# A time-mix and MLP block on eight cores: two additions given to accumulating transfers, three steps reordered

## The chip, the cores and the metric

The kernel runs on the eight cores of one Trainium2 chip. Each core takes two of the 16 sequences and works alone; nothing is exchanged. The time is that of the slowest core, in microseconds (us) on the device. Five engines work side by side in each core, each with its own queue of instructions, run in order: TensorE (PE in the profile; its weight loads are PEld), VectorE (DVE), ScalarE (ACT), GpSimd (POOL) and SyncE (SP), which here only issues transfers. They wait for each other by semaphores.

## The reference, cut to what matters

```python
xn = layernorm(x)                                    # x: (16, 512, 256)
# attention branch (RWKV-6 time mix); xx is the previous token minus this one
xxx = xn + xx * time_maa_x
m = tanh(xxx @ time_maa_w1) -> five parts, each @ its time_maa_w2   # mw, mk, mv, mr, mg
xf = xn + xx * (time_maa_f + mf)                     # for f in w, k, v, r, g
r, k, v = xr @ W_r, xk @ W_k, xv @ W_v
g = silu(xg @ W_g)
w = time_decay + tanh(xw @ time_decay_w1) @ time_decay_w2
# per head of 16, over the 512 tokens:
#   y_t = r_t (S + u k_t v_t);  S = S * exp(-exp(w_t)) + k_t v_t
y = groupnorm_per_head(wkv6(r, k, v, w, time_faaaa)) * ln_gamma + ln_beta
a = (y * g) @ W_o
# MLP branch on the same xn
z = layernorm(xn) * ln_gamma2 + ln_beta2
b = xn + 0.5 * (silu(z @ dequant(fc1) + fc1_bias) @ dequant(fc2) + fc2_bias)
out = xn + a + b
# dequant(q) = (q - 128) * scale, the scale per group of 128 rows and column
```

## The kernel before

All is float32. A core's two sequences are cut into four **units** of 256 tokens, 0 to 3; units 0 and 1 are the halves of the first sequence. Most tiles hold channels on the 128 partitions (two channel tiles, `CT`) and the 256 tokens of a unit along the free axis.

For each unit the same steps run, spread over the engines:

- `normalise` (ScalarE) writes the normalised tokens, `xn_turn` (TensorE) transposes them, `xn` (ScalarE) copies them to `xnT`; `shift` and `mix_rank` (VectorE) make the difference `xx` and the input `xxx` of the mixes.
- `rank`, `mixes` (TensorE) give the mixes V, W, K, R; ScalarE's `mix` copies each to `mixed[f]` with its bias; VectorE's `scale_mix` (L1171) multiplies it by `xx`, and then `xnT` is added. For units 0 and 1 VectorE does that addition too (`add_early`, L1176). For units 2 and 3 GpSimd does it with a transfer inside SBUF that adds while it writes (`add_xn`, L434, 256 KB each). Consumers wait with `mixed_up`, on the semaphore of the one or the other.
- `project` (TensorE) multiplies a mixed input by its weights. W goes through `decay_rank` (tile `td`, tanh on ScalarE) and `decay_out`, which fills two tiles: `dw`, the decay, and `mg`, the gate's mix. ScalarE's `decays` takes two exponentials of `dw`; `mix(n, G_)` copies `mg`, VectorE scales and adds it, and only then can G be projected.
- ScalarE's `keys` and `receptances` copy k and r out. VectorE's `levels` then forms products of r, k and the decays over pairs, fours and eights of tokens (for TensorE's `scores`, for the state within blocks of 8 tokens), and the decays of a whole block, which ScalarE's `grows` spreads into `grow`.
- TensorE's `keys_by_token`, `values_by_token` and `rises` make what each block adds to the state. ScalarE's `odd_rises` and VectorE's `even_rises` write it into `start`, one stripe of four after the other; VectorE's `scan` (L1284) runs the recurrence over the blocks, `times_r` (L1294, four pieces a unit) multiplies the states by r, and TensorE's `sum_y` sums them into y. `inside_first` and `inside_last` (VectorE) add the part within blocks.
- The MLP: `second_norm`, `z_turn`, `z`, `split_z`, then `mlp_in` in three products of high and low parts; `mlp_silu` (ScalarE); the output accumulates `mlp_products` (fc2, L655) and `mix_products` (W_o, L661) in one tile. `group_var`, `inverse`, `deviation`, `group_rstd`, `group_norm` and `gate` (VectorE, L1333 and L1341) make the gated y that `mix_products` needs.
- The weights of the MLP are dequantised once, on VectorE: `scale_fc1` (L1129), rounded by ScalarE (L1005) and split by `split_fc1` (L1135); `scale_fc2` (L1140).

The order of work is written out by hand at the end of each engine's block; units overlap, so that in the loop over `s` unit `s` is in its state part, unit `s + 1` in its projections and unit `s - 1` in its output. TensorE's results go to a ring of seven PSUM banks. The list `tiles()` gives the order in which tiles take banks, and `bank_free` makes TensorE wait until the tile seven places earlier has been copied out.

Of the kernel before, what the change touches and what calls it, by code (L numbers as in the profile page):

```python
# [60 lines left out]
def tiles():  # L61

    def of(u, *names):
        return [(name, u) for name in names]

    last = UNITS - 1
    order = of(0, "xn", "w1", *MIXES, "v", "td") + of(1, "xn") + of(0, "k", "mg", "dw", "r")
    order += of(1, "w1") + of(0, "g") + of(1, *MIXES) + of(2, "xn") + of(0, *SCORES, "kt", "vt", "z")
    order += of(1, "v", "td") + of(0, *RISES) + of(1, "k", "mg", "dw", "r")
    order += of(0, FCS[0]) + of(1, "g") + of(0, *FCS[1:3]) + of(2, "w1") + of(0, FCS[3]) + of(1, "z", *SCORES)  # L70
    for s in range(1, last):
        n, q = s + 1, s - 1
        order += of(s, "kt", "vt") + of(n, *MIXES) + of(s, FCS[0]) + of(q, "var") + of(s, FCS[1], *RISES, FCS[2])
        if n < last:
            order += of(n + 1, "xn")
        order += of(s, FCS[3]) + of(n, "v", "td", "k") + of(q, "rstd") + of(n, "mg", "dw", "r", "g")
        order += of(q, *OUTS) + of(n, "z")
        if n < last:
            order += of(n + 1, "w1")
        order += of(n, *SCORES)  # L80
    s, q = last, last - 1
    order += of(s, "kt", "vt", FCS[0]) + of(q, "var") + of(s, *RISES, *FCS[1:]) + of(q, "rstd")
    return order + of(q, *OUTS) + of(s, "var", "rstd")
# [23 lines left out]
def time_mix_and_mlp(nc, x, vectors, time_maa_w1, time_maa_w2, decay_w1, decay_w2, w_proj, w_o,  # L107
                     fc1_q, fc1_s, fc2_q, fc2_s, fc2_b, out):
    ctx = ExitStack()
    with ctx:  # L110
# [212 lines left out]
        def mixed_up(eng, n, f):  # L323

            if f == G_:
                eng.wait_ge(g_mixed, n + 1)
            elif n < 2:
                eng.wait_ge(mix_ready, n * (COUNT - 1) + order(f))
            else:
                eng.wait_ge(mix_added[f], (n - 1) * 16)  # L330

        block = ctx.enter_context(nc.Block())

# [56 lines left out]
        def _(pool):  # L390
# [57 lines left out]
                last = nc.gpsimd.tensor_copy(gather[:, i, i * HT:(i + 1) * HT], same_head[:])  # L448
            last.then_inc(gathers_ready, 1)
            layer_norms(2)  # L450
            for n in range(2, UNITS):
                for f in MIX_ORDER[:-1]:
                    add_xn(n, f)

        @block.tensor
        def _(pe):
# [25 lines left out]
            def xn_turn(n):  # L482
                pe.wait_ge(norm_ready, n + 1)
                transpose_in("xn", n, xn_tok)
# [51 lines left out]
            def project(n, f, name):  # L536

                mixed_up(pe, n, f)
                if n == 0:
                    pe.wait_ge(proj_loaded[WEIGHT_OF[f]], 16)  # L540
                    if f == V_:
                        pe.wait_ge(wv_centred, 1)
                w = wp_sb[WEIGHT_OF[f]]
                fill(name, n, [p for a in range(CT) for p in sum_of(half(a), [
                    (w[:, c, half_w(a)], mixed[f][:, c]) for c in range(CT)])])
# [160 lines left out]
            project(0, V_, "v")  # L706
            decay_rank(0)
            xn_turn(1)
            project(0, K_, "k")
            decay_out(0)  # L710
            project(0, R_, "r")
            rank(1)
            project(0, G_, "g")
# [83 lines left out]
        def _(act):  # L797
# [93 lines left out]
            def receptances(n):  # L891
                filled("r", n)
                if n >= 2:
                    act.wait_ge(z_done, (n - 1) * GROUPS)
                activation(rk[n % 2][:, 0], pair("r", n), ACT.Copy).then_inc(act_drained, 1)
# [96 lines left out]
            values(0)  # L992
            decay_rank(0)
            xn(1)
            keys(0)
            mix(0, G_)
            decays(0)
            receptances(0)
            rank(1)
            normalise(2)  # L1000
# [7 lines left out]
            keys_by_token(0)  # L1008
            values_by_token(0)
            z(0)  # L1010
            grows(0)

            values(1)
            decay_rank(1)
            odd_rises(0)
            keys(1)
            mix(1, G_)
            decays(1)
# [63 lines left out]
        def _(dve):  # L1082
# [300 lines left out]
            scale_mix(0, G_)  # L1383
            add_early(0, G_)
            carry_over(0)
            levels(0)
            scale_fc1()
            scale_mix(1, V_)
            add_early(1, V_)
            scale_mix(1, W_)  # L1390
            add_early(1, W_)
            inside_first(0)
            for f in MIX_ORDER[2:-1]:
                scale_mix(1, f)
                add_early(1, f)
            split_fc1()
            split_z(0)
            even_rises(0)
# [13 lines left out]
            for s in range(1, UNITS - 1):  # L1412
                n, q = s + 1, s - 1
                inside_first(s)
                if s == 1:
                    y_out(q)
                inside_last(s)
                for f in MIX_ORDER[:-1]:
                    scale_mix(n, f)
                inverse(q)  # L1420
                even_rises(s)
                scan(s)
                for g in range(GROUPS):
                    times_r(s, g)
                scale_mix(n, G_)
                add_early(n, G_)
                group_norm(q)
                gate(q)
                carry_over(s + 1)
                if s == 1:  # L1430
                    scale_fc2()
                if n + 1 < UNITS:
                    shift(n + 1)
                    mix_rank(n + 1)
                levels(n)
                y_out(s)
                residual(q)
                add_out(q)
                split_z(n)
# [70 lines left out]
```

## Time and profile before

| | |
|---|---|
| time, median of 3 runs | 196.11 us (195.37 to 196.39) |
| the profiled execution's own time | 195.79 us |
| its span, slowest core (core 0) | 194.0 us |
| spans of the eight cores | 190.0 to 194.0 us |
| PE busy | 170.8 us, 88% |
| DVE busy | 156.1 us, 80% |
| ACT busy | 113.9 us, 59% |
| POOL busy | 27.1 us, 14% |

The span runs from the first to the last instruction of a core. Busy shares are means over stages with different limits: near the start all weights arrive, from about 25 us to 75 us units 0 and 1 run with the MLP's weights being prepared, then the loop runs over two turns and the last unit is finished alone. A time in a row is in us from the start of the span.

### The profile page before, as it was taken

The page shows a single profiled execution, that of the slowest core. Times are in us where ns is not written, and L with a number is a line of the kernel's source. Part 1 is how long each engine was busy: PE and PEld are TensorE (multiplying, and loading weights), DVE is VectorE, ACT ScalarE, POOL GpSimd, SP SyncE. Part 2 cuts the span into 40 slices and gives each one's busy share as a digit, 9 for nine tenths or more (in the row PEclk, how much of TensorE's full clock was granted, in tenths as well). Part 3 has the DMA queues.
Part 4 walks back from the last instruction along what each step waited for, and adds up shares of the span by engine and source line. Part 5 has one row for each costly group of instructions (what it writes and reads, how often), then busy time and mean ns, then how long its engine had stood idle before and what let it go on. Part 6 is the DMA issues. An engine that isn't in the chain of part 4 may idle for free. (4 is left out here: it accounts for less than half of the span.)

```text
span 194.0 us, 4026 instructions; the slowest of 8 cores (190.0 to 194.0 us)
## 1 busy us (share of the span) xinstructions
PE 170.8 (88%) x1602; PEld 128.0 (66%) x1602; DVE 156.1 (80%) x264; ACT 113.9 (59%) x229; POOL 27.1 (14%) x63
## 2 busy tenths in 40 slices
PE   7656999399699299997969999997999999999994
PEld 6435685367686067975547769865587699675972
DVE  4379879999999998699999549799997299994512
ACT  3326598799955619887860149986861379910100
POOL 2559640000000000810000000900000000000000
PEclk9975998889999958999997999999999999999999
DMA  4899980000000000590000010680000100000101
GB/s 114 226 275 322 310 234 0 2 3 0 3 0 0 0 3 0 81 140 3 0 0 2 0 59 0 94 129 0 0 0 0 57 0 3 0 3 0 58 1 54
DMA packets 8435, 10.57 MB, mean 54 GB/s; under 512 B 896, under 2 KB 7904, under 8 KB 8160
## 3 DMA queue, kind: packets, MB, share of 16 engines
q1 hardware_dynamic: 6240, 8.21, 14.6%
q0 software_dynamic: 2176, 2.10, 7.6%
q8 instruction: 13, 0.21, 0.4%
q14 instruction: 6, 0.05, 0.1%
HBM read 7.16 MB, written 1.05 MB: 42 GB/s over the span
## 5 line engine op out<-in xcount | busy, mean ns | idle before, releaser
L1294 DVE TENSOR_TENSOR z_buf<-start,rk 128x2048 f32<-128x2048 f32 x16 | 35.8, 2286 | 0.1
L655 PE MATMUL ring<-fc_sb,y 128*128 128x256 f32 x128 | 31.2, 399 | 1.9 <-DVE fc_sb L1140 1.9
L655 PEld LDWEIGHTS ring<-fc_sb,y 128*128 128x128 f32 x128 | 24.9, 199 | 7.4 <-issue 3.9
L626 PE MATMUL y_ps<-z_buf,gather 128*32 128x256 f32 x256 | 18.7, 413 | 4.9 <-DVE z_buf L1294 4.9
L434 POOL DMA_DIRECT2D mixed<-xnT x8 | 10.0, 1983 | 89.4 <-DVE mixed L1171 89.4
L462 PE MATMUL ring<-hT_hi,fc_hi 128*128 128x256 f32 x64 | 19.4, 303 | 0.0
L462 PE MATMUL ring<-hT_lo,fc_hi 128*128 128x256 f32 x64 | 18.0, 282 | 0.0
L462 PE MATMUL ring<-hT_hi,fc_lo 128*128 128x256 f32 x64 | 18.0, 281 | 0.0
L854 ACT ACTIVATE mixed<-ring,vec 128x256 f32<-128x256 f32 x40 | 15.6, 499 | 1.7 <-PE ring L502 1.7
L626 PEld LDWEIGHTS y_ps<-z_buf,gather 128*32 128x32 f32 x256 | 7.0, 115 | 14.0 <-DVE z_buf L1294 7.2
L969 ACT ACTIVATE y<-ring,vec 128x256 f32<-128x256 f32 x32 | 13.3, 499 | 4.4 <-PE ring L462 4.4
L1171 DVE TENSOR_TENSOR mixed<-mixed,xx 128x512 f32<-128x512 f32 x20 | 13.5, 687 | 2.8 <-ACT mixed L854 2.7
L462 PEld LDWEIGHTS ring<-hT_hi,fc_hi 128*128 128x128 f32 x64 | 12.1, 189 | 2.2 <-issue 1.7
L462 PEld LDWEIGHTS ring<-hT_lo,fc_hi 128*128 128x128 f32 x64 | 12.1, 189 | 0.1
L462 PEld LDWEIGHTS ring<-hT_hi,fc_lo 128*128 128x128 f32 x64 | 12.0, 188 | 0.0
L462 PE MATMUL ring<-mixed,wv_sb 128*128 128x256 f32 x32 | 9.8, 459 | 2.4 <-DVE mixed L1176 2.4
L557 PE MATMUL ring<-e,head_ones 128*64 128x256 f32 (+2 forms) x64 | 9.7, 431 | 1.5 <-DVE e L1208 1.5
L1275 DVE SCALAR_TENSOR_TENSOR start<-ring,parity,start 128x128 f32<-128x128 f32 x32 | 8.6, 342 | 2.8 <-ACT start L926 2.7
L910 ACT ACTIVATE vx<-ring,here 128x512 f32<-128x512 f32 x16 | 9.7, 690 | 1.7 <-PE ring L581 1.7
L462 PEld LDWEIGHTS ring<-mixed,wv_sb 128*128 128x128 f32 x32 | 7.1, 232 | 4.2 <-DVE mixed L1176 3.1
L1284 DVE TENSOR_TENSOR_SCAN start<-grow,start 128x1056 f32<-128x1056 f32 x4 | 9.4, 2358 | 0.4
L462 PE MATMUL ring<-mixed,wg_sb 128*128 128x256 f32 x32 | 7.9, 390 | 1.5 <-DVE mixed L1176 1.5
(149 smaller groups left out, 357.1 us busy)
## 6 DMA issues: line engine op xcount, KB each, us to landing
mixed<-xnT POOLq DMA_DIRECT2D x8, 256.0 KB, 6.1
y<-fc_q SPq DMA_DIRECT2D x1, 1024.0 KB, 11.3
y<-fc_s SPq DMA_DIRECT2D x1, 1024.0 KB, 13.2
fc_sb<-fc_q SPq DMA_DIRECT2D x1, 1024.0 KB, 14.0
sc<-fc_s SPq DMA_DIRECT2D x1, 1024.0 KB, 12.8
out<-resid SPq DMA_DIRECT2D x3, 256.0 KB, 2.5
x_sb<-x SPq DMA_DIRECT2D x2, 256.0 KB, 3.6
x_sb<-x SPq DMA_DIRECT2D x1, 512.0 KB, 8.8
```

The source lines that it names most:

```text
L434: nc.gpsimd.dma_start(mixed[f][:, :, :], xnT[:, :, tok(n, 1)], accum_op=ALU.add).then_inc(mix_added[f], 16)
L462: last = nc.tensor.matmul(ring[0:rows, AT[name, u] % RING, part], w, m, start=start, stop=stop)
L557: last = nc.tensor.matmul(ring[rows, AT[name, n] % RING, at:at + width], head_ones[:], e[:, a], start=True, stop=True)
L626: last = nc.tensor.matmul(y_ps[rows, g // 2], gather[:, k], z[:, i * 2 + lo, a], start=(k == 0), stop=(k == STRIPES - 1))
L655: nc.tensor.matmul(out, y1[q % 2][:, f, t * P:(t + 1) * P], fc2_sb[:, f], start=(f == 0), stop=False)
L854: last = activation(mixed[f][:, a], pair(TILE_OF[f], n)[:, a], ACT.Identity, bias=vec[:, k:k + 1])
L910: last = activation(vx[:, i].rearrange("p t c -> p (t c)"), bank("vt", u), ACT.Copy, scale=here[:, i:i + 1])
L969: last = activation(y1[u % 2][:, f + k], pair(f"fc{f}", u)[:, k], ACT.Silu, bias=vec[:, FC1B + f + k:FC1B + f + k + 1])
L1171: tt(m, m, xx[n % 2][:, :, :], ALU.mult).then_inc(mix_scaled, 1)
L1275: last = nc.vector.scalar_tensor_tensor(s, own[:, :, t], parity[:, 0:1], s, ALU.mult, ALU.add)
L1284: nc.vector.tensor_tensor_scan(s, grow[:, :, :].rearrange("p l i -> p (l i)"), s, 0.0, ALU.mult, ALU.add).then_inc(scan_done, 1)
L1294: tt(z_of(u, g)[:, :, :, :], start[:, g * lanes:(g + 1) * lanes, 0:BLOCKS].unsqueeze(3).to_broadcast([P, lanes, BLOCKS, STEP]), rk[u % 2][ ...
```

## The change

Four edits, with the same arithmetic as before:

1. For unit 1, the additions of `xnT` to the mixes K and R go from VectorE (`add_early`) to GpSimd's accumulating transfers (`add_xn`), which stand in GpSimd's queue behind the last `layer_norms`. VectorE scales both ahead of `inside_first(0)`. Those who need the two mixes wait for the transfers.
2. For unit 0, `decay_out` stands ahead of K's projection on TensorE, and the gate's mix and the decays ahead of the keys on ScalarE; the list of tiles follows.
3. VectorE scales fc1 ahead of `levels(0)` instead of behind it, and in the first turn of the loop fc2 ahead of `group_norm(0)` and `gate(0)` instead of behind them and `carry_over`.
4. ScalarE's `grows(0)` moves from ahead of `values(1)` to behind `odd_rises(0)`.

```diff
     last = UNITS - 1
-    order = of(0, "xn", "w1", *MIXES, "v", "td") + of(1, "xn") + of(0, "k", "mg", "dw", "r")
+    order = of(0, "xn", "w1", *MIXES, "v", "td") + of(1, "xn") + of(0, "mg", "dw", "k", "r")
...
             if f == G_:
                 eng.wait_ge(g_mixed, n + 1)
-            elif n < 2:
+            elif n == 0 or n == 1 and f in (V_, W_):
                 eng.wait_ge(mix_ready, n * (COUNT - 1) + order(f))
             else:
-                eng.wait_ge(mix_added[f], (n - 1) * 16)
+                eng.wait_ge(mix_added[f], (n - (f in (V_, W_))) * 16)
...
             layer_norms(2)
+            for f in MIX_ORDER[2:-1]:
+                add_xn(1, f)
             for n in range(2, UNITS):
...
             xn_turn(1)
+            decay_out(0)
             project(0, K_, "k")
-            decay_out(0)
             project(0, R_, "r")
...
             xn(1)
-            keys(0)
             mix(0, G_)
             decays(0)
+            keys(0)
             receptances(0)
...
             z(0)
-            grows(0)
-
             values(1)
             decay_rank(1)
             odd_rises(0)
+            grows(0)
             keys(1)
...
             carry_over(0)
+            scale_fc1()
             levels(0)
-            scale_fc1()
             scale_mix(1, V_)
             add_early(1, V_)
             scale_mix(1, W_)
             add_early(1, W_)
-            inside_first(0)
             for f in MIX_ORDER[2:-1]:
                 scale_mix(1, f)
-                add_early(1, f)
+            inside_first(0)
             split_fc1()
...
                 add_early(n, G_)
+                if s == 1:
+                    scale_fc2()
                 group_norm(q)
                 gate(q)
                 carry_over(s + 1)
-                if s == 1:
-                    scale_fc2()
```

## Rows read from the trace of the kernel before

**Rows 1.** Spans of the cores, with the mean granted TensorE clock.

```profile
core 0: 194.0 us, clock 0.940
...
core 4: 192.1 us, clock 0.957
```

**Rows 2.** Core 0 by stretch: length, each engine's busy time, granted clock, DMA.

```profile
core 0: us, PE busy (x) PEld busy (x) DVE busy (x) ACT busy (x) POOL busy (x), PEclk, DMA share, GB/s
...
36.00:74.00 38.00, 31.04 (x328) 21.96 (x328) 37.15 (x54) 27.50 (x55) 0.00 (x0) 0.87 0.01 2
```

**Rows 3.** Timeline of VectorE, core 0; in brackets idle time before, and what ended it.

```profile
25.09 0.70 DVE L1171 TENSOR_TENSOR mixed<-mixed,xx 128x512 f32<-128x512 f32 x1 [1.58 <-ACT mixed L854]
...
26.96 0.69 DVE L1186 TENSOR_TENSOR e<-e,rk 128x512 f32<-128x512 f32 x1 [0.39 <-ACT rk L895]
...
32.71 2.28 DVE L1129 SCALAR_TENSOR_TENSOR y<-y,y 128x2048 f32<-128x2048 int32 x1
...
40.57 0.69 DVE L1171 TENSOR_TENSOR mixed<-mixed,xx 128x512 f32<-128x512 f32 x1
...
43.23 2.28 DVE L1135 TENSOR_TENSOR fc_lo<-y,fc_hi 128x2048 fp32r<-128x2048 f32 x1
...
46.03 2.15 DVE L1275 SCALAR_TENSOR_TENSOR start<-ring,parity,start 128x128 f32<-128x128 f32 x8
...
50.55 0.67 DVE L1171 TENSOR_TENSOR mixed<-mixed,xx 128x512 f32<-128x512 f32 x1
...
77.10 2.49 DVE L1171 TENSOR_TENSOR mixed<-mixed,xx 128x512 f32<-128x512 f32 x4
```

**Rows 4.** Around the fc2 weights: VectorE and TensorE of core 0, TensorE of core 4.

```profile
96.38 0.86 DVE L1333 SCALAR_TENSOR_TENSOR y_sb<-y_sb,vec,ring 128x256 f32<-128x256 f32 x2
...
98.11 2.26 DVE L1140 SCALAR_TENSOR_TENSOR fc_sb<-fc_sb,sc 128x2048 f32<-128x2048 int32 x1
...
100.63 5.38 PE L655 MATMUL ring<-fc_sb,y 128*128 128x256 f32 x16 [1.92 <-DVE fc_sb L1140]
...
100.14 3.69 PE L655 MATMUL ring<-fc_sb,y 128*128 128x256 f32 x16 [1.47 <-DVE fc_sb L1140]
```

**Rows 5.** Timeline of TensorE, core 0; L528 begins the pair's eight products.

```profile
21.07 1.89 PE L462 MATMUL ring<-mixed,wk_sb 128*128 128x256 f32 x8
22.89 0.48 PE L528 MATMUL ring<-tdh,w2g_sb 64*128 64x256 f32 x1
...
23.95 1.99 PE L462 MATMUL ring<-mixed,wr_sb 128*128 128x256 f32 x8
...
37.98 0.75 PE L478 MATMUL ring<-ident,z_tok 128*128 128x128 f32 x4 [2.94 <-ACT z_tok L819]
...
42.05 2.06 PE L598 MATMUL ring<-vx,kt_sb 32*32 32x128 f32 x128
```

**Rows 6.** Timeline of ScalarE, core 0.

```profile
20.69 0.39 ACT L859 ACTIVATE tdh<-ring 128x256 f32<-128x256 f32 x1 [0.43 <-PE ring L516]
...
35.03 1.91 ACT L1005 ACTIVATE fc_hi<-y 128x2048 fp32r<-128x2048 f32 x1 [1.99 <-DVE y L1129]
...
42.86 1.11 ACT L918 ACTIVATE grow<-d 128x1024 f32<-128x1024 f32 x1
...
44.55 1.72 ACT L926 ACTIVATE start<-ring,parity 128x256 f32<-128x256 f32 x4
...
47.28 0.91 ACT L854 ACTIVATE mixed<-ring,vec 128x256 f32<-128x256 f32 x2
```

**Rows 7.** Load of the fc1 scales: its issue, and us to landing.

```profile
8.08 0.87 SPq L364 DMA_DIRECT2D y<-fc_s  x1
...
y<-fc_s SPq DMA_DIRECT2D x1, 1024.0 KB, 13.2
```

**Rows 8.** GpSimd's accumulating transfers: the first issue, and the eight landings.

```profile
78.10 1.40 POOL L434 DMA_DIRECT2D mixed<-xnT  x1 [51.10 <-DVE mixed L1171]
...
DMA to landing us min/median/max: 4.4/6.1/7.4
```

**Rows 9.** TensorE of core 2: the V projection of unit 1.

```profile
38.40 3.62 PE L462 MATMUL ring<-mixed,wv_sb 128*128 128x256 f32 x8
```

## The prediction

> **What bounds the kernel now.** The spans come first: core 0 sets the time with 194.0 us at a granted clock of 0.940, core 4 is next with 192.1 [rows 1]. The profiled execution's own time is 195.79 us, so 1.8 us lie around the span. The median of the runs, 196.11, stands 0.3 us above it; the sum below is made against 195.79, and those 0.3 us are added at its end.
>
> Then the busy times by stretch: from 36 to 74 us VectorE works 37.15 of 38 us [rows 2]. Its timeline from 23 us on has two waits ahead of that stretch, 1.58 us for the gate mix that ScalarE writes and 0.39 us for r [rows 3]. So up to 74 us VectorE's queue sets the pace, and what is taken out of it there comes off the end, as long as nothing that it waits for becomes late. It then stands for TensorE's last y sum, but that sum's queue has itself waited for VectorE's z blocks, so it moves with them.
>
> From 74 us on I read TensorE's timeline. It waits 1.92 us at its first fc2 product until VectorE has scaled the fc2 weights (98.11, 2.26 us) [rows 4]. Its chain runs on from there to the rise products of the next unit, and those set VectorE's even rises; so a stall taken out at 98.7 us comes off the end too.
>
> **Decay's second product ahead of K.** On TensorE the decay and gate pair takes 1.06 us (22.89 to 23.95) and the K projection 1.82 (21.07 to 22.89) [rows 5]. The pair needs the tanh, which ends at 21.08 [rows 6]; so it can run from about 21.2 to 22.3, K to 24.1, and r's products, now done at 25.9, to 26.0. ScalarE then has the gate mix (0.9 us, as in unit 1 [rows 6]) at 23.3, well ahead of r. VectorE becomes free at 25.09 - 1.58 = 23.5 and finds the gate mix ready: the wait of 1.58 us goes. With the exponentials and K's copies moved ahead, r's copy is the next thing in ScalarE's queue when its products end, and is done by about 26.7 where VectorE gets it at 26.96 now [rows 3]. Nothing else of this reorder is on the path: the tiles that trade ring banks follow the unit's own mixes, which are read long before.
>
> **fc1 scaling ahead of the levels.** VectorE would reach the levels at 24.9, 1.8 us before r. The scaling of the fc1 weights (2.28 us [rows 3]) fills that: 24.9 to 27.15, with r there at 26.7; its data are there, the last of the two loads being issued at 8.08 and landing 13.2 us later [rows 7]. The 0.39 us wait goes too. The levels take 32.71 - 26.96 = 5.75 us and end at 32.9, where levels and scaling now end together at about 34.9: a gain of 1.58 + 0.39 = 2.0 us. The levels' operands for TensorE's scores come 0.2 us later than now, which is hidden: the queue behind them stands 2.94 us at the transpose of z, for ScalarE [rows 5]. That wait shrinks, too: ScalarE's rounding of the fc1 weights stood 1.99 us for the scaling [rows 6], which now ends at 27.15, so it starts at 33.04, and all behind it in ScalarE's and TensorE's queues (z transpose, V, decay rank, rises) moves 2.0 us forward. The rises, 42.05 to 44.1 now, come at 40.1 to 42.1.
>
> **K and R of unit 1 by accumulating transfers.** The four operations on them take VectorE 43.23 - 40.57 = 2.66 us; two scalings alone, by the four of the next unit that take 2.49 in a row, 1.25 [rows 3]. Gain 1.4 us, so VectorE comes to the even rises 2.0 + 1.4 = 3.4 us earlier, 42.6 instead of 46.03. Is everything there that it waits for? The odd rises on ScalarE can begin at 42.15, when TensorE's rises end, and take 1.72 for four stripes [rows 6], the first by 42.6: just in time. The growth factors (1.11 us), moved behind the odd rises, end at 44.8; VectorE asks for them at 44.8 for the scan. These two have no slack left; each 0.1 us of lateness costs 0.1.
>
> The transfers themselves: K is scaled by 36.3, GpSimd has been idle for long (51.10 us ahead of its first transfer of before [rows 8]) and nothing else is in its queue; with an allowance of 0.3 us K's is issued at 36.6. The eight transfers of before took 4.4 to 7.4 us to landing, median 6.1 [rows 8]. K lands at 41.0, 42.7 or 44.0. TensorE wants it at 42.1, and ScalarE's keys cannot run before the growth factors end at 44.8 anyway. What VectorE needs from it is the gate mix of unit 1, after the scan, at 50.55 - 3.4 = 47.15. The way there is K's projection (1.9), keys (1.0 between the end of the odd rises, 46.27, and the gate mix at 47.28; they overlap, I take 1.2) and the gate mix (0.9) [rows 5, 6]: 4.0 us, so K may land as late as 43.15 without cost. I take it between the shortest and the median, as only two transfers are in flight where there were four: no cost; the longest would cost 0.85. R is issued at most 1.4 us later, the length of such an issue [rows 8], and wanted behind K's projection and the decay pair at 45.1: with 6.1 it is there at 44.1. Behind TensorE's wait for K stand the decay pair, r, and fc1's first products; only the decay pair's gate half is soon asked for, and that is the way just priced. V and W keep their additions on VectorE. ScalarE's copy of a later normalised x also waits for these transfers, tens of us afterwards: nothing.
>
> The Trainium skill (SBUF — State Buffer, Who interferes with whom) says that GpSimd and VectorE lock a shared port pair, and that a transfer issued by GpSimd can be starved of descriptors by some VectorE operations. The issue of 1.40 us beside VectorE's scalings shows no such block [rows 3, 8]; by the rule it would go as in the second rival.
>
> From the scan on everything moves by 3.4 us. First term: **3.4 us**. If the early gate mix brought nothing it would be 1.4; it cannot be much above 3.4, since TensorE's rises come no earlier.
>
> **fc2 scaling ahead of group norm.** It starts at 96.38 instead of 98.11 and ends at 98.65; TensorE's queue arrives at 100.63 - 1.92 = 98.7 and doesn't stand. Gain 1.9 us. Group norm and gate (1.73 us) now end at 100.4 [rows 4]; the products that need them come behind 16 fc2 products, at 98.7 + 3.6 = 102.3. VectorE's work after the gate ends where it did. On core 0 those 16 products took 5.38 us, at a clock that fell behind the wait, on core 4 3.69 [rows 4]: without the wait, core 0 wins another 1.7. Second term: **1.9 us, and 1.7 more on core 0**.
>
> **Sum.** Core 0: 194.0 - 3.4 - 1.9 - 1.7 = 187.0. Core 4, which waited only 1.47 us there and then had no fall: 192.1 - 3.4 - 1.5 = 187.2. So the slowest core is at 187.2, the time 189.0, and with the 0.3 us between profile and median 189.3 us.
>
> **The rivals.** First, the clock takes part of it back (25%). On core 2 the V projection behind the same wait took 3.62 us [rows 9], where a projection of this size took 1.89 at K [rows 5]: the lower level of the clock. The rises stand behind it, and there is now no slack at the odd rises, so all 1.7 us would be lost: 191.0. A lone fall elsewhere on one of eight cores, as on core 0 at the fc2 products, costs the same. Against it: the idle time ahead of the z transpose shrinks from 2.94 to about 0.9 us.
>
> Second, K is late because its issue is held until the splitting of fc1 ends, at 42.0 (5%): by the shortest landing it comes at 46.4, 3.3 after 43.15, and the time is 192.6.
>
> Third, on the other side: K's transfer is slow in itself. Each us after 43.15 costs one; the gain of 6.8 us (196.1 to 189.3) is used up when K lands at 50, 13.4 us after its issue, and at 15 us the time is 197.7. For it: the longest of eight already took 1.7 times the shortest. Against it: nearly twice that longest would be needed, with fewer in flight. 3%.
>
> Fourth, the fc2 move does not do what it says (4%): TensorE stands for the gate instead. That needs 1.9 us of lateness in group norm before it begins; if the whole 1.9 and core 0's 1.7 stayed, core 0 would be at 190.6 and the time 192.7.
>
> Fifth, the reverse of the first (8%): a fall of the clock that the slowest core has elsewhere now does not come, and the time is 189.3 - 1.7 = 187.6.
>
> **How the numbers follow.** The forecast as worked out has 55%, its own range 188 to 190.7. The range of 187 to 193 takes in the first, second, fourth and fifth rivals. A change of 0.5%, 1 us, is about what a measurement here can tell from none: faster (under 195.1) holds all but the third rival and mistakes of several terms, 92%; within it 5%; slower 3%.
>
> **What would show it.** VectorE should start the gate mix of unit 0 at about 23.5, the levels at 27.2, the even rises at 42.6 and the gate mix of unit 1 at 47.2, with no wait above 0.3 us between; TensorE should stand about 0.9 us for the z transpose and not at all at its first fc2 product, near 95. Wrong would be: a wait of that second gate mix for ScalarE, K's projection starting after 43.2, even rises waiting for odd rises, or a wait ahead of the first product of fc2 or of the mixed values.

## The result, and the profile after

The changed kernel takes 189.45 us, the median of 4 runs (188.94 to 189.69); the kernel before took 196.01 us in 4 runs beside it. The ratio is 0.9665 with a 95% interval of 0.9632 to 0.9698: 6.6 us less. 189.3 us was forecast. The profiled execution's own time is 189.69 us and its longest span 187.9 us, so again 1.8 us lie around the span. Three of the kernels further down (K's transfer held, twice, and G by transfer) also had executions in which the cores of one die ran at a lower granted clock; their times and rows are those of undisturbed executions (one of the first, two of the second, five of the third) or of the undisturbed die.

Spans and granted clocks of the kernel after, four of its eight cores:

```profile
core 0: 187.9 us, clock 0.964
...
core 3: 185.4 us, clock 0.982
core 4: 185.6 us, clock 0.982
core 5: 187.0 us, clock 0.962
```

Core 0 still ends last, but the cores now fall into two groups: 2, 3, 4 and 7 end at 185.4 to 185.9, and 0, 1, 5 and 6 at 187.0 to 187.9, with the lower clocks. Against [rows 1] core 0 is 6.1 us shorter and core 4 6.5.

Core 0 by stretch, columns as in [rows 2]:

```profile
36.00:74.00 38.00, 32.58 (x363) 23.97 (x362) 37.46 (x56) 29.61 (x59) 2.65 (x2) 0.96 0.10 16
```

VectorE works 37.46 of these 38 us, where it worked 37.15: it is still the bound of the stretch. GpSimd's 2.65 us are the two new issues.

The timeline of VectorE, core 0, after, which answers to [rows 3] and to VectorE's part of [rows 4]:

```profile
24.06 0.69 DVE L1119 TENSOR_TENSOR xx<-xnT 128x512 f32<-128x512 f32 x1 [1.23 <-ACT xnT L832]
...
25.59 0.69 DVE L1172 TENSOR_TENSOR mixed<-mixed,xx 128x512 f32<-128x512 f32 x1
...
26.96 2.25 DVE L1130 SCALAR_TENSOR_TENSOR y<-y,y 128x2048 f32<-128x2048 int32 x1
...
29.13 0.68 DVE L1187 TENSOR_TENSOR e<-e,rk 128x512 f32<-128x512 f32 x1
...
37.52 1.28 DVE L1172 TENSOR_TENSOR mixed<-mixed,xx 128x512 f32<-128x512 f32 x2
...
44.52 2.15 DVE L1276 SCALAR_TENSOR_TENSOR start<-ring,parity,start 128x128 f32<-128x128 f32 x8
...
49.04 0.67 DVE L1172 TENSOR_TENSOR mixed<-mixed,xx 128x512 f32<-128x512 f32 x1
...
93.69 2.29 DVE L1141 SCALAR_TENSOR_TENSOR fc_sb<-fc_sb,sc 128x2048 f32<-128x2048 int32 x1
95.89 0.87 DVE L1334 SCALAR_TENSOR_TENSOR y_sb<-y_sb,vec,ring 128x256 f32<-128x256 f32 x2
```

The gate mix (25.59) has no bracket any more: the wait of 1.58 us is gone. The fc1 scaling (26.96) stands ahead of the levels (29.13), which wait for nothing. The two scalings of K and R (37.52) take 1.28 us. There is no wait at the even rises (44.52) nor at the gate mix of unit 1 (49.04). fc2 is scaled ahead of group norm (93.69).

Absolute times of core 0 are about 2 us later than forecast (25.59 for 23.5, 44.52 for 42.6), because it came late into the stretch. So stretches are compared from here on by the distance of two starts on the same core: **A**, from `xx` of unit 1 to the even rises of unit 0; **B**, from there to the first `times_r` of unit 0; **D**, from the scan of unit 1 to the first fc2 product; **E**, from there to the scan of unit 2; **S**, from the first scaled mix of unit 0 to `xx` of unit 1; **C**, from the levels to the scan of unit 1. All are read in the profiled execution, on all eight cores:

| stretch | before | after |
|---|---|---|
| A | 24.11 to 24.13 (core 2 24.72, core 6 22.69) | 20.44 to 20.49 |
| B | 5.83 | 5.83 |
| D | 16.79 | 15.08 |
| E | 25.04, core 0 26.72 | 25.03 |

A core that meets no delay ahead of A is close to the instants forecast. VectorE of core 3, after, at `xx` of unit 1 and at the even rises:

```profile
21.47 0.72 DVE L1119 TENSOR_TENSOR xx<-xnT 128x512 f32<-128x512 f32 x1
...
41.96 2.15 DVE L1276 SCALAR_TENSOR_TENSOR start<-ring,parity,start 128x128 f32<-128x128 f32 x8
```

The even rises were forecast at 42.6.

TensorE, core 0, after, for [rows 5] and the fc2 rows of [rows 4]:

```profile
17.08 3.78 PE L464 MATMUL ring<-mixed,wv_sb 128*128 128x256 f32 x8 [2.38 <-DVE mixed L1177]
20.79 0.69 PE L517 MATMUL ring<-mixed,dw_sb 128*64 128x256 f32 x1
...
38.02 0.66 PE L480 MATMUL ring<-ident,z_tok 128*128 128x128 f32 x4 [1.29 <-ACT z_tok L821]
38.60 1.96 PE L464 MATMUL ring<-mixed,wv_sb 128*128 128x256 f32 x8
...
41.68 1.90 PE L600 MATMUL ring<-vx,kt_sb 32*32 32x128 f32 x128
43.51 1.99 PE L464 MATMUL ring<-mixed,wk_sb 128*128 128x256 f32 x8
...
96.23 3.69 PE L657 MATMUL ring<-fc_sb,y 128*128 128x256 f32 x16 [0.21 <-DVE fc_sb L1141]
```

Three things are to be seen. The wait at the transpose of z fell from 2.94 to 1.29 us, and V behind it takes 1.96 us, at the higher of the clock's two levels; on core 2 of before it took 3.62 [rows 9]. K of unit 1 (43.51) follows the rises without a wait for its transfer. And at the first fc2 product 0.21 us are left of 1.92, and the 16 products take 3.69 us where they took 5.38. The first two rows show what kept core 0 back in S: V of unit 0 took 3.78 us, nearly twice 1.96, and the product behind it still 0.69. On cores 2 and 7 V took 3.63 us too, but the product behind it 0.43, and S is 7.4 there: the lower level cost time where it lasted beyond V.

ScalarE, core 0, after, for two of [rows 6]; the growth factors now follow the odd rises:

```profile
43.58 1.80 ACT L928 ACTIVATE start<-ring,parity 128x256 f32<-128x256 f32 x4
45.05 1.24 ACT L920 ACTIVATE grow<-d 128x1024 f32<-128x1024 f32 x1
```

GpSimd, core 0, after: the issue of K's transfer, then its kind, size and the us to landing:

```profile
38.52 1.40 POOL L434 DMA_DIRECT2D mixed<-xnT  x1 [8.32 <-DVE mixed L1172]
...
mixed<-xnT POOLq DMA_DIRECT2D x1, 256.0 KB, 4.1
```

K landed at 42.6, 4.1 us after its issue and 0.9 us before TensorE took it. The other new transfer, R's, took 5.2 us; those of before took 4.4 to 7.4 [rows 8]. The Trainium skill (SBUF — State Buffer, Who interferes with whom) describes how VectorE can hold off the descriptors of a transfer that GpSimd issues; this issue took 1.40 us beside VectorE's queue, as in [rows 8], and no run here shows such a block.

Where a span is long although its stretches A, B, D and E are as on all cores, the core either began late or the clock was at its lower level somewhere else. The first scaled mix starts at 14.1 to 15.6 us: VectorE's first work on x starts at 3.42 to 4.34 us, when x has landed, and 10.6 to 11.5 us go by from there. TensorE of core 5, after, behind the waits ahead of the last score and the y sum of unit 1:

```profile
61.21 1.08 PE L559 MATMUL ring<-e,head_ones 128*64 128x512 f32 x4 [1.48 <-DVE e L1209]
64.25 1.94 PE L628 MATMUL y_ps<-z_buf,gather 128*32 128x256 f32 x16 [1.96 <-DVE z_buf L1295]
...
68.87 1.75 PE L628 MATMUL y_ps<-z_buf,gather 128*32 128x256 f32 x16
```

And the same rows of core 3, after:

```profile
60.81 1.08 PE L559 MATMUL ring<-e,head_ones 128*64 128x512 f32 x4 [1.48 <-DVE e L1209]
63.85 1.39 PE L628 MATMUL y_ps<-z_buf,gather 128*32 128x256 f32 x16 [1.96 <-DVE z_buf L1295]
...
67.93 1.07 PE L628 MATMUL y_ps<-z_buf,gather 128*32 128x256 f32 x16
```

The waits are the same. Core 3's third y sum takes 1.39 us and its last 1.07, so the lower level is soon over; on core 5 it lasts through the last (1.75). That is 1.2 us in stretch C, on cores 5 and 6. On cores 0 and 1 the same 1.2 us stand in S: 8.5 to 8.6 us where the others have 7.2 to 7.4.

### The profile page after: what moved, and what is told of

Read it like the earlier page. It is cut to its first block and busy times, and to the rows that moved or that the text cites. A ratio compares the mean times of both kernels' runs of the same rounds, so it can differ in the third digit from the quotient of the medians.

```text
span 187.9 us, 4026 instructions; the slowest of 8 cores (185.4 to 187.9 us)
## 1 busy us (share of the span) xinstructions
PE 168.4 (90%) x1602; PEld 126.9 (68%) x1602; DVE 154.2 (82%) x262; ACT 113.7 (61%) x229; POOL 31.8 (17%) x65
## 3 DMA queue, kind: packets, MB, share of 16 engines
HBM read 7.16 MB, written 1.05 MB: 44 GB/s over the span
## 5 line engine op out<-in xcount | busy, mean ns | idle before, releaser
L657 PE MATMUL ring<-fc_sb,y 128*128 128x256 f32 x128 | 29.5, 383 | 0.2 <-DVE fc_sb L1141 0.2
L657 PEld LDWEIGHTS ring<-fc_sb,y 128*128 128x128 f32 x128 | 23.8, 190 | 5.2 <-issue 2.2
L434 POOL DMA_DIRECT2D mixed<-xnT x10 | 12.5, 1877 | 77.6 <-DVE mixed L1172 77.6
L628 PE MATMUL y_ps<-z_buf,gather 128*32 128x256 f32 x256 | 17.4, 389 | 4.8 <-DVE z_buf L1295 4.8
L663 PE MATMUL ring<-wo_sb,y_sb 128*128 128x256 f32 x32 | 8.3, 386 | 0.6 <-DVE y_sb L1327 0.6
```

Source lines behind the costliest of these rows:

```text
L434: nc.gpsimd.dma_start(mixed[f][:, :, :], xnT[:, :, tok(n, 1)], accum_op=ALU.add).then_inc(mix_added[f], 16)
L628: last = nc.tensor.matmul(y_ps[rows, g // 2], gather[:, k], z[:, i * 2 + lo, a], start=(k == 0), stop=(k == STRIPES - 1))
L657: nc.tensor.matmul(out, y1[q % 2][:, f, t * P:(t + 1) * P], fc2_sb[:, f], start=(f == 0), stop=False)
L663: last = nc.tensor.matmul(out, y_sb[q % 2][:, c, t * P:(t + 1) * P], wo_sb[:, c], start=False, stop=(c == CT - 1))
```

## The experiments

The theory is the prediction's sum: A shortens by the two waits and the two additions, D by the wait at fc2, and core 0's E by its lower clock. The rivals are that the clock makes or takes part of this, that K's transfer or the odd rises have no slack, and that one of the moves does nothing. Times are medians; "before" is the kernel before on the same chip (196.28 us for the first four kernels, 196.34 for the next four, 196.42 for the next three, 196.09 for the last).

### fc2 scaled behind the gate

```diff
-                if s == 1:
-                    scale_fc2()
                 group_norm(q)
                 gate(q)
                 carry_over(s + 1)
+                if s == 1:
+                    scale_fc2()
```

> The changed kernel with the fc2 scaling put back behind group norm, gate and carry-over. Theory A (VectorE's queue sets the pace up to 74 us, TensorE's from there): TensorE stands about 1.7 to 1.9 us at its first fc2 product on every core, and a core whose clock falls behind that wait loses up to 1.7 us more; so 189.45 + 1.7 = 191.2 us where no core falls, up to 192.9. Theory B (the gain came from TensorE's clock, which stayed at its higher level from 25 to 45 us, and the single VectorE and fc2 terms count little): under 190 us.

192.44 us, ratio 0.9823 (0.9792 to 0.9854). D is 16.79 on all eight cores, E 26.72 on cores 0, 1, 2 and 6 and 25.03 on the others. TensorE at the first fc2 product, core 0:

```profile
97.09 3.52 PE L657 MATMUL ring<-fc_sb,y 128*128 128x256 f32 x9 [1.92 <-DVE fc_sb L1141]
```

The same place on core 3:

```profile
96.26 3.69 PE L657 MATMUL ring<-fc_sb,y 128*128 128x256 f32 x16 [1.92 <-DVE fc_sb L1141]
```

The wait is back on every core, 1.92 us, and the lower clock behind it on four: on core 0 the first nine products took 3.52 us where core 3 did sixteen in 3.69. So the wait costs 1.71 us in D, and the fall 1.69 more on the cores that have it. Both terms of the sum are shown.

### K and R of unit 1 added by VectorE

```diff
-            elif n == 0 or n == 1 and f in (V_, W_):
+            elif n < 2:
...
-                eng.wait_ge(mix_added[f], (n - (f in (V_, W_))) * 16)
+                eng.wait_ge(mix_added[f], (n - 1) * 16)
...
-            for f in MIX_ORDER[2:-1]:
-                add_xn(1, f)
...
                 scale_mix(1, f)
+                add_early(1, f)
```

> The changed kernel with the additions for K and R of unit 1 back on VectorE, behind each scaling; everything else as changed, so the z transpose waits no longer than in the changed kernel. Theory A: two operations of 0.6 to 0.7 us more in VectorE's queue, even rises 1.4 us later counted from the levels, 190.9 us. Theory B: TensorE's clock stays up all the same, so 189.5 us.

190.42 us, ratio 0.9708 (0.9666 to 0.975). VectorE, core 3, `xx` of unit 1 and the even rises:

```profile
21.96 0.69 DVE L1117 TENSOR_TENSOR xx<-xnT 128x512 f32<-128x512 f32 x1 [0.17 <-ACT xnT L830]
...
43.87 2.15 DVE L1274 SCALAR_TENSOR_TENSOR start<-ring,parity,start 128x128 f32<-128x128 f32 x8
```

A is 21.91 here and 1.45 longer than after on every core: the two additions, forecast at 1.4, and nothing else. The median time rose by 1.0 us; single executions of this kernel lie 1.3 us apart. The granted clock from 25 to 50 us stays at 1.00, so the transfers do not buy it.

### Decay's second product behind K

```diff
-    order = ... + of(0, "mg", "dw", "k", "r")
+    order = ... + of(0, "k", "mg", "dw", "r")
...
-            decay_out(0)
             project(0, K_, "k")
+            decay_out(0)
...
+            keys(0)
             mix(0, G_)
             decays(0)
-            keys(0)
```

> The changed kernel with decay's second product back behind K's projection on TensorE, and the gate mix and decays behind the keys on ScalarE, with the old order of the bank tiles. Theory A: VectorE waits about 1.6 us for the gate mix of unit 0 again and the levels start 1.6 us later counted from xxx of unit 1, 191.0 us. Theory B: TensorE's clock is unchanged from 25 to 45 us, 189.5 us.

192.1 us, ratio 0.9793 (0.9754 to 0.9832). A is 22.12 (+1.66) on seven cores, and 20.71 (+0.25) on core 2. VectorE at the gate mix, core 0:

```profile
24.58 0.70 DVE L1172 TENSOR_TENSOR mixed<-mixed,xx 128x512 f32<-128x512 f32 x1 [1.58 <-ACT mixed L856]
```

The same on core 2:

```profile
23.01 0.69 DVE L1172 TENSOR_TENSOR mixed<-mixed,xx 128x512 f32<-128x512 f32 x1 [0.17 <-ACT mixed L856]
```

The move is worth 1.66 us on seven cores, where 1.58 was forecast. On core 2 there is almost no wait to remove, and its V of unit 0 took 1.99 us at a granted clock of 1.00 from 15 to 20 us, while core 0's took 3.52 at 0.66. In the kernel before the same holds: the wait is 1.55 to 1.58 us on the seven cores whose V took 2.42 to 3.78 us, and 0.16 on core 6, whose V took 1.99 and whose A is 22.69. So the wait of [rows 3] comes of the order together with a slow V ahead of it. This rests on cores that differ; no run held the clock up in the old order.

The median time rose by 2.7 us, more than the 1.6 expected. Cores 5 and 6, the slowest (190.8 us), lost most of the rest to the lower clock at three places: the products of the mixes (2.0 us instead of 1.15), S (8.6 to 8.7) and C (24.0).

### fc1 scaled behind the levels

```diff
-            scale_fc1()
             levels(0)
+            scale_fc1()
```

> The changed kernel with the fc1 scaling back behind the levels. Theory A: VectorE reaches the levels before r and waits 1.8 us, so the even rises come 1.8 us later: 191.2 us; the z transpose also stands longer (about 2.9 us instead of 1.3), as ScalarE's rounding waits for the scaling. Theory B: that longer wait brings the lower clock back between 35 and 45 us and with it most of the gain goes, 192 us or more.

192.44 us, ratio 0.9814 (0.9791 to 0.9836). A is 22.25 to 24.04, that is 1.8 to 3.6 us longer. VectorE, core 7, at the levels and the even rises:

```profile
26.04 0.69 DVE L1187 TENSOR_TENSOR e<-e,rk 128x512 f32<-128x512 f32 x1 [1.71 <-ACT rk L897]
...
45.36 2.16 DVE L1276 SCALAR_TENSOR_TENSOR start<-ring,parity,start 128x128 f32<-128x128 f32 x8 [1.64 <-ACT start L928]
```

TensorE, core 7:

```profile
37.05 1.12 PE L480 MATMUL ring<-ident,z_tok 128*128 128x128 f32 x4 [3.41 <-ACT z_tok L821]
37.95 3.62 PE L464 MATMUL ring<-mixed,wv_sb 128*128 128x256 f32 x8
```

Without the fc1 scaling in its place the gate wait turns into a wait for r of 1.71 us, so the two moves are one: each needs the other. The late scaling then brings the wait at the transpose of z to 3.41 us on all cores; on core 7 V runs at the lower level (3.62), the odd rises come late and the even rises wait 1.64 us. On core 0 V takes 1.97 us and only the 1.8 are lost; on the other seven it takes 2.98 to 3.62. That is the prediction's first rival, at the place it named, when the wait is long: it costs up to 1.8 us more.

### Growth factors ahead of the odd rises

```diff
             z(0)
+            grows(0)
             values(1)
             decay_rank(1)
             odd_rises(0)
-            grows(0)
```

> The changed kernel with ScalarE's growth factors back ahead of unit 1's values, so the odd rises start about 1.0 us later while VectorE's scan finds the factors early. By the prediction's sum (even rises have no slack) VectorE waits about 1.0 us at the even rises and the time is 190.3 us. By the trace of the changed kernel, where the odd rises start 0.9 us ahead of the even ones, about half a us is hidden: VectorE waits 0.4 to 0.6 us, 189.9 us. If growth factors and odd rises were both hidden: no wait and 189.45.

189.75 us, ratio 0.9676 (0.9653 to 0.9699): not told apart from the change in time. In the trace A is 0.70 us longer on five cores, 0.18 on core 2 and as after on cores 3 and 5. VectorE, core 0:

```profile
44.00 2.16 DVE L1276 SCALAR_TENSOR_TENSOR start<-ring,parity,start 128x128 f32<-128x128 f32 x8 [0.59 <-ACT start L928]
```

Putting 1.11 us of growth factors [rows 6] ahead of the odd rises costs 0.7 on five cores. So the odd rises had 0.4 us of slack there, not none. On cores 3 and 5, whose V of unit 0 took 1.99 us and whose TensorE did not stand at the transpose of z, all of it was hidden.

### K's transfer held until fc1 is split

```diff
+            pool.wait_ge(fc_ready, 1)
             for f in MIX_ORDER[2:-1]:
                 add_xn(1, f)
```

> The changed kernel with GpSimd waiting for the end of fc1's splitting before it issues the transfers for K and R, so K is issued about 5.6 us later and lands at about 48.2 us on core 0's clock instead of 42.6. The prediction's price: K may land until about 44 without cost (43.15 in its numbers) and each us after that costs one; the gate mix of unit 1 reaches VectorE at about 52.2 instead of 49.0, 3.3 us, time 192.7. Rival: the price is higher, as TensorE stands some 5 us and its clock falls for the r and fc1 products, 194 us or more. Rival: ScalarE and TensorE have other work there and half is hidden, 191 us.

One time, 194.22 us. GpSimd, core 6:

```profile
42.24 2.65 POOL L434 DMA_DIRECT2D mixed<-xnT  x2 [12.23 <-DVE fc_lo L1137]
```

TensorE of the same core:

```profile
46.34 3.78 PE L465 MATMUL ring<-mixed,wk_sb 128*128 128x256 f32 x8 [4.85 <-DMA mixed<-xnT]
```

K comes 4.1 us after the issue, where the second rival put it. B grows by 5.3 to 6.2 us on cores 4 to 7, not by 3.3: TensorE stood 4.85 us, and K behind it took 3.78 us instead of 1.99. The last kernel below takes the two apart.

### The fc2 move alone

The kernel before, with one edit:

```diff
                 scale_mix(n, G_)
                 add_early(n, G_)
+                if s == 1:
+                    scale_fc2()
                 group_norm(q)
                 gate(q)
                 carry_over(s + 1)
-                if s == 1:
-                    scale_fc2()
```

> The kernel before with only the fc2 scaling moved ahead of group norm and gate. Theory A: the second term alone, 1.7 us on each core and up to 3.4 on a core whose clock fell behind that wait: 196.0 - 1.7 to 3.4, so 192.6 to 194.3 us. Theory B: under 1 us.

193.04 us, ratio 0.9831 (0.9806 to 0.9856). TensorE, core 3:

```profile
98.11 2.18 PE L655 MATMUL ring<-fc_sb,y 128*128 128x256 f32 x9 [0.21 <-DVE fc_sb L1140]
```

D is 15.08 on all cores. Alone the move is worth 3.3 us, and the rest of the change alone (the first kernel) 3.8; together they gave 6.6. The two alone make 7.1, 0.5 more than together; executions of this kernel lie 1.0 us apart, so they add up as far as these times can tell. Of the 3.3 us D holds 1.7, and E is 25.0 on every core: no core falls any more behind that wait.

### Products in the wait ahead of V of unit 0

Three matrix products that the kernel does not need, written to a tile that is overwritten later, while TensorE waits for the first gated mix:

```diff
             mixes(0)
+            for _ in range(3):
+                nc.tensor.matmul(y_ps[:, 0], w1_sb[:, 0, 0:P], xxx[:, 0], start=True, stop=True)
```

> The changed kernel with three further matrix products of 256 columns, whose result nobody uses, on TensorE between the mixes and V's projection of unit 0, where it stands 2.4 us for VectorE. In the changed kernel V's projection there took 2.7 to 3.8 us and xx of unit 1 came 2 us late on cores 0 and 1, the slowest. If the lower clock is what delays these cores, V's projection falls to 2.0 to 2.4 us, xx of unit 1 is never later than VectorE's own queue brings it, and the slowest core gains 1.5 to 2 us: 187.7 us. If the products come in the way at the lower clock, V starts up to 0.3 us later and nothing is gained: 189.5 us.

189.29 us, ratio 0.9646 (0.9629 to 0.9663): not told apart from the change. TensorE, core 0:

```profile
13.59 1.56 PE L709 MATMUL y_ps<-xxx,w_sb 128*128 128x256 f32 x6
16.02 1.99 PE L464 MATMUL ring<-mixed,wv_sb 128*128 128x256 f32 x8 [0.87 <-DVE mixed L1179]
```

V of unit 0 takes 1.99 us instead of 3.78, and S is 7.16 to 7.19 on all eight cores: the products keep the clock up there. The time hardly follows. In the profiled execution, the fastest of five (188.19 us), the slowest core (core 5, 186.4 us) has no fall in S to E but began late: its first scaled mix starts at 15.38 us, as x landed late on it (VectorE's first work on x at 4.31 us, on the others at 3.30 to 3.95). In each of the other four one core ended at 187.5 to 187.7 us with a granted clock of 0.964 to 0.971; where it fell there is not shown. My expectation of a larger gain missed that one core is enough to set the time.

### Products in three waits

The same, with three such products of another weight tile also ahead of the last score of unit 1 and ahead of the third y sum of unit 0:

```diff
+            def fill_wait(out):
+                for _ in range(3):
+                    nc.tensor.matmul(out, wp_sb[0][:, 0, 0:P], wp_sb[0][:, 0], start=True, stop=True)
...
+                        if n == 1 and k == 3:
+                            fill_wait(bank(name, n)[:, 0:TU])
...
+            bank_free(pe, AT["kt", 1])
+            fill_wait(bank("kt", 1)[:, 0:TU])
```

> The changed kernel with three further matrix products, whose result nobody uses, in each of three waits of TensorE: the one of e8 between the mixes and V of unit 0 (2.4 us), and the two behind the levels of unit 1, ahead of the last score (1.5 us) and ahead of y sum 2 (2.0 us). If what still separates the slowest core from the others is the lower clock behind these two waits (y sum 2 to the mixes at 66 to 72 us took up to 1.2 us longer there), all cores come within 1 us of each other at about 185 to 186 us and the time is 187.3 to 187.8. If the clock falls all the same, as in e8, 189.3. If the products come in the way, 189.5 or more.

188.1 us, ratio 0.9582 (0.9555 to 0.9609). Spans are 185.2 to 186.1 on all eight cores, and S, A, B, C, D and E each agree on all of them within 0.04 us. With the three falls gone the slowest core is 0.2 us from where the cores of the change without a fall in S or C already were. What is left between the cores lies ahead of S: the first scaled mix starts at 14.18 to 15.01 us.

### G by transfer, fc2 scaled earlier

G of unit 1 is added by an accumulating transfer too, its projection moved behind the next unit's mix rank, and fc2 scaled ahead of the last `times_r`. The core of the edit:

```diff
-            for f in MIX_ORDER[2:-1]:
+            for f in MIX_ORDER[2:]:
                 add_xn(1, f)
...
-            add_early(1, G_)
...
                 if s == 1:
                     scale_fc2()
+                    scale_mix(n, G_)
+                    add_early(n, G_)
+                    times_r(s, GROUPS - 1)
```

> The changed kernel with unit 1's G added by a transfer too (its projection and ScalarE's gates moved behind the third fc1 products and w1 of unit 2), and fc2 scaled one state product earlier. If VectorE's queue still sets the pace up to 74 us, the operation taken out is worth 0.6 us, even rises to levels of unit 1 13.2 us instead of 13.8; fc2's earlier scaling takes the last 0.2 us of TensorE's wait. Together 0.8 us: 188.6 us. If by now TensorE or ScalarE set the pace there, or G's transfer is late, no gain: 189.4 us or more.

188.06 us, ratio 0.9574 (0.9529 to 0.9619). B is 5.10 (0.73 less) and D 14.70 (0.38 less), together 1.1 where 0.8 was expected. The 0.2 us hand-over at fc2 can be removed too.

### All of these together

The edits of the last two kernels in one.

> e9 and e10 together. If both are worth what they are said to be worth and add up: 189.4 - 0.8 - 1.8 = 186.8 us. If the products of e9 do not hold the clock, 188.5 us.

186.98 us (186.87 to 187.1 in 6 runs), ratio 0.9526 (0.9497 to 0.9555): it beats both kernels, the changed one by 2.5 us. Spans of two cores, the most even clock of all runs:

```profile
core 0: 184.1 us, clock 1.000
...
core 2: 185.1 us, clock 0.991
```

TensorE, core 0, at the place where core 5 of after fell:

```profile
58.68 1.56 PE L700 MATMUL ring<-wv_sb 128*128 128x256 f32 x6
...
61.18 1.56 PE L700 MATMUL ring<-wv_sb 128*128 128x256 f32 x6
62.88 1.07 PE L630 MATMUL y_ps<-z_buf,gather 128*32 128x256 f32 x16
```

### K's transfer held, with products in the wait

```diff
+            pool.wait_ge(fc_ready, 1)
             for f in MIX_ORDER[2:-1]:
                 add_xn(1, f)
...
+            bank_free(pe, AT["k", 1])
+            for _ in range(8):
+                nc.tensor.matmul(bank("k", 1)[:, 0:TU], wp_sb[0][:, 0, 0:P], wp_sb[0][:, 0], start=True, stop=True)
```

> e6 with eight matrix products of 256 columns, whose result nobody uses, in TensorE's wait for K's transfer (4.85 us in e6, where K's projection behind it took 3.78 us instead of 1.99 and VectorE waited 5.20 us for the gate mix of unit 1). If the price in e6 is lateness, 3.4 us, and 1.8 us of lower clock on top, K's projection takes 2.0 us again, VectorE waits 3.3 to 3.5 us, and the time is 192.8 us. If the longer projection in e6 comes from the transfers still running beside it, it stays at 3.8 and VectorE waits 5.2.

Two times, 191.96 and 193.12 us. TensorE, core 6:

```profile
41.82 3.72 PE L729 MATMUL ring<-wv_sb 128*128 128x256 f32 x16
46.75 1.99 PE L465 MATMUL ring<-mixed,wk_sb 128*128 128x256 f32 x8 [1.21 <-DMA mixed<-xnT]
```

B is 9.35 to 9.43, 3.52 to 3.6 us longer than after. K's projection is at the higher level, 1.99 us, and on core 6 the 1.8 us between this kernel and the one held without products (B + 5.3) is that projection's 3.78. So lateness costs 3.5 us and the clock 1.8 there. On cores 4, 5 and 7 of the kernel without products the decay pair behind K ran at the lower level too (0.63 us instead of 0.38 for a product), and the clock cost 2.3 to 2.6.

## Why the prediction came out, step by step

**Decay's second product ahead of K: right in size, on most cores.** The gate-mix wait of 1.58 us is gone, and putting the step back costs 1.66 on seven cores. What the prediction did not say is why the wait was there: it stands only on cores where V of unit 0 ran at the lower clock (core 2 of that experiment, with a fast V, lost 0.25).

**fc1 ahead of the levels: right.** The wait of 0.39 is gone, and the levels no longer wait for r; undone, a wait of 1.7 to 1.8 takes its place.

**K and R by transfers: right.** 1.4 us forecast, 1.45 measured by undoing it. The transfer's allowance was on the safe side: K lands 4.1 us after its issue, 0.3 us under the shortest of [rows 8], and TensorE does not wait.

**First term: 3.4 forecast, 3.67 measured** (A, 24.13 to 20.46 on core 0). The step that was mis-sized is the worth of a wait, taken from its bracket. From `xx` of unit 1 to the gate mix it is 3.19 us before and 1.53 after (24.06 to 25.59), so the wait of 1.58 was worth 1.66; from the gate mix to what follows its addition 1.87 before (25.09 to 26.96) and 1.37 after (25.59 to 26.96), so the wait of 0.39 was worth 0.50. With 1.45 for the additions that is 3.61; the bracket is shorter than the distance of the starts. "No slack" at the odd rises was too strict as well: VectorE came 0.27 us earlier than the working had it, and found them.

The reason given for a ceiling, that TensorE's rises come no earlier than by 2.0 us, failed. Counted from `xx` of unit 1 they start at 20.15 us before and 17.62 after on core 0, 2.53 earlier, and on cores 1 to 5 and 7 they start 3.3 to 4.7 earlier (20.92 to 22.36 before, 17.60 to 17.64 after). V of unit 1 had taken 2.99 to 3.62 us on those six and takes 1.97 now. Where even rises wait, they come 0.43 us behind the end of the rises (fc1 behind the levels, core 1: 20.73 + 1.90 + 0.43 = 23.06). With 2.0 us alone those of core 4 would have come at 20.92 - 2.0 + 1.77 + 0.43 = 21.1 us, an estimate, and not at 20.45. So at the place where the first rival has the clock take, it gave, and the prediction did not count on that. That this step held is in part luck.

**Second term: 1.9 forecast, 1.71 measured** (D, 16.79 to 15.08). The hand-over was left out: scaling ends at 95.98, and TensorE starts at 96.23, 0.25 us later, as it did before (100.37 to 100.63). TensorE stands 0.21 us for it. The 1.7 us more on core 0 is 1.69 in E, and the first experiment shows it on whichever cores have the fall.

**Sum: 187.2 forecast for the slowest core, 187.9 measured.** Here the working missed. It took the spans of cores 0 and 4 and subtracted the terms. Core 0's own account is, in stretches: start of the mixes 1.08 later (0.92 of it because x landed later, VectorE's first work on it starting at 4.34 us and not at 3.42), S 1.08 longer, A 3.67 shorter, C 1.19 shorter, D 1.71 and E 1.69 shorter, together 6.1, and 194.0 - 6.1 = 187.9. Core 4: A 3.67, D 1.70 (the working took 1.5, from a bracket of 1.47) and S 1.09 shorter (8.42 to 7.33), the start 0.2 later and what follows E 0.2 shorter, together 6.5, so 185.6 and not 187.2. Which core has a fall of the clock in S and C, 1.1 to 1.3 us each, and when x lands, changed from before to after, and the sum treated these as fixed. That it came near is partly luck: the cores without a fall in S or C beat it by 1.3 to 1.8 us, and those with one lie between 0.2 below it and 0.7 above.

**First rival (the clock takes part back).** Its named place, V of unit 1 behind the wait for z, did not happen in the change: the wait is 1.29 us (0.9 forecast) and V takes 1.96. Its second half, "a lone fall elsewhere on one of eight cores", did, on four of them (cores 0, 1, 5 and 6), at 1.2 us where it was priced at 1.7. In the kernel with products in three waits S and C are short on all eight cores: these falls are what stands between 189.45 and 188.1 us. **Second rival:** the transfer was not held, and its price was too small, 192.6 against 194.22: a late K also runs at half the clock. **Third:** no transfer was slow. **Fourth:** TensorE does not stand for the gate. **Fifth:** the reverse, no falls at all, is what the kernels with products give, 188.1 against the 187.6 named, but not the change itself.

What stays open: which core falls where was not settled. No run put the products into the kernel before, so what the clock alone is worth there is not shown. Behind the same waits of 1.48 and 1.96 us the lower level lasted through the last y sum on core 5 and was over by then on core 3.

## What to carry to other kernels

Cost a moved step by the distance between two instants of the same core, before and after, not by absolute times, and make the sum on a core without a fall of the clock; then add what a fall costs once, since the slowest core sets the time: in each of the four runs of the changed kernel it ended at 187.2 to 187.9 us with a granted clock of 0.962 to 0.973, while others ended at 185.1 to 185.4. A wait of TensorE is worth more than its length where the clock falls behind it, and a wait of VectorE may itself be the tail of such a fall (here 1.58 us behind a slow V). A few products that kept TensorE busy in its waits of about 2 us cost nothing on the path here, and were worth 1.3 us on top of the change.

## What the runs showed of the hardware

- A lone projection of eight products takes 1.99 us at the higher level of TensorE's clock (2.4 GHz) and 3.78 at the lower (1.2 GHz). In the kernel with fc2 put back the lower level stood behind the wait of 1.92 us at fc2 on four of eight cores, and behind the wait of 2.36 us at V of unit 0 on six (2.6 to 3.7 us; 1.99 on cores 1 and 2), in the same execution.
- An accumulating transfer of 256 KB inside SBUF took GpSimd 1.40 us to issue at the two places shown, and landed 4.1 to 7.4 us after its issue began. The Trainium skill (DMA: Bandwidth & Descriptors, Anatomy of one DMA — SWDGE (gpsimd) path) fits a transfer issued by GpSimd with about 2.0 us plus its bytes at 436 GB/s, which would be an estimate of 2.6 us for this size; the measured one is longer, and the measurement decides here.
- Between the end of VectorE's fc2 scaling and TensorE's first product on it lie 0.25 us, before and after.
